# First layer norm: statistics taken in the preparation block, and the sort's edge lists read beside the degrees

**Profiler page.** The page is one execution under the profiler, slowest core; times in us unless marked ns, Lnnn a source line. Parts: engine busy times, 40 slices in busy tenths (PEclk is TensorE's granted clock), DMA queues, the critical chain, the costliest instruction groups (busy, mean ns, idle before and its releaser), DMA issues. The chain is left out here.

```text
span 8230.9 us, 112316 instructions
## 1 busy us (share of the span) xinstructions
PE 4781.1 (58%) x18843; PEld 3445.4 (42%) x18844; DVE 4990.2 (61%) x11504; ACT 2759.3 (34%) x7455; POOL 4689.3 (57%) x4964
## 2 busy tenths in 40 slices
PE   3611355555555557945666666666456666666663
PEld 2511233433333346833444444444334444444442
DVE  6878533333333342166777777777667777777777
ACT  0000244444444422313434443433234343443332
POOL 1000477777777720007777777776077777777751
PEclk7555677777777778976777777777677777777776
DMA  2000233333333330024444444445244444444453
GB/s 62 28 12 0 56 105 105 105 105 105 105 105 105 105 71 13 0 72 133 132 132 132 132 135 134 132 132 117 87 127 135 133 132 132 132 132 132 132 110 97
DMA packets 330145, 833.31 MB, mean 101 GB/s; under 512 B 91700, under 2 KB 159730, under 8 KB 316510
## 3 DMA queue, kind: packets, MB, share of 16 engines
q0 software_dynamic: 234096, 645.74, 29.3%
q1 hardware_dynamic: 89490, 178.63, 6.1%
q10 hardware_dynamic: 6268, 6.40, 0.2%
HBM read 789.78 MB, written 42.27 MB: 101 GB/s over the span
## 5 line engine op out<-in xcount | busy, mean ns | idle before, releaser
L1603 POOL DMA_INDIRECT gat_g_feat<-feat_table,gat_g_idx x3232 | 3079.4, 953 | 1799.1 <-issue 946.5
L1865 PE MATMUL bank<-gat_g_feat,gat_g_hot 128*128 128x260 f32 x6464 | 2286.9, 514 | 920.2 <-DVE gat_g_feat L1764 658.8
L1865 PEld LDWEIGHTS bank<-gat_g_feat,gat_g_hot 128*128 128x128 f32 x6464 | 1553.5, 255 | 1397.1 <-issue 1054.7
L860 POOL DMA_INDIRECT gcn_rows<-y_table,gcn_idx x1616 | 1528.0, 946 | 518.0 <-issue 467.9
L1784 DVE TENSOR_TENSOR acc<-bank,acc 128x260 f32 x3232 | 1376.2, 426 | 588.3 <-PE bank L1865 227.2
L912 PE MATMUL bank<-gcn_rows,gcn_hot 128*128 128x256 f32 x3232 | 1174.8, 527 | 866.6 <-issue 457.9
L1643 ACT ACTIVATE gat_g_dist<-row,rel 128x128 bf16<-128x128 f32 x3232 | 1030.8, 389 | 1671.2 <-PE bank L1865 1659.1
L899 DVE TENSOR_TENSOR acc<-bank,acc 128x256 f32 x1616 | 686.4, 425 | 1354.5 <-PE bank L912 1280.7
L912 PEld LDWEIGHTS bank<-gcn_rows,gcn_hot 128*128 128x128 f32 x3232 | 805.5, 261 | 1235.4 <-issue 748.8
L1764 DVE TENSOR_TENSOR gat_g_feat<-gat_g_feat,bank 128x1024 f32<-128x1024 f32 x808 | 978.4, 1211 | 7.5 <-ACT gat_g_feat L1628 7.5
L884 ACT ACTIVATE gcn_dist<-row,srel 128x128 bf16<-128x128 f32 x1616 | 515.9, 389 | 25.2
(11 more groups left out here) (380 smaller groups left out, 4227.2 us busy)
## 6 DMA issues: line engine op xcount, KB each, us to landing
gat_g_rel_rows<-rel_table SPq DMA_DIRECT2D x104, 1024.0 KB
gat_g_feat<-feat_table,gat_g_idx POOLq DMA_INDIRECT x3232
gcn_rows<-y_table,gcn_idx POOLq DMA_INDIRECT x1616, 2.7
feat_table<-table SPq DMA_DIRECT2D x5, 1300.0 KB, 5.4
feat_table<-acc SPq DMA_DIRECT2D x5, 1300.0 KB, 5.4
y_table<-acc SPq DMA_DIRECT2D x1, 6400.0 KB, 21.0
x_table<-acc SPq DMA_DIRECT2D x1, 6400.0 KB, 20.3
h_table<-h SPq DMA_DIRECT2D x1, 6400.0 KB, 21.2
```

Of the source, the lines that this page charges most:

```text
L860: nc.gpsimd.indirect_dma_start(out=rows[:, s, k], out_offset=None, in_=T.y, in_offset=bass.IndirectOffsetOnAxis(ap=idx[:, s, k:k + 1].bitc ...
L1603: nc.gpsimd.indirect_dma_start(out=feat[:, ring, base + k], out_offset=None, in_=T.feat, in_offset=bass.IndirectOffsetOnAxis(ap=idx[:, q, ...
L1865: nc.tensor.matmul(S.bank[k][:, 0:ROW], hot[:, g % 2, k * P:(k + 1) * P], feat[:, ring, base + g * GROUP + k], start=True, stop=True).then ...
```

**Timings so far.**

| | before |
|---|---|
| median of 3 runs | 8240.88 us (8239.88 to 8242.35) |
| profiled execution, device time | 8232.91 us |
| its span in the profile | 8230.9 us |
| busy in the span: VectorE / TensorE / GpSimd / ScalarE | 4990.2 / 4781.1 / 4689.3 / 2759.3 us |
| mean granted TensorE clock | 0.736 of full speed |

**Reference program.**

```python
def _layernorm(x, axis=-1, eps=1e-05):
    m = jnp.mean(x, axis=axis, keepdims=True)
    v = jnp.var(x, axis=axis, keepdims=True)
    return (x - m) / jnp.sqrt(v + eps)

# first layer, on _layernorm(x)
deg = jnp.zeros((N,), dtype=x.dtype).at[src].add(1.0)
dinv = deg ** (-0.5)
coef = dinv[src_sl] * dinv[dst_sl]
msg = x[dst_sl] * coef[:, None]
agg = jax.ops.segment_sum(msg, src_sl, num_segments=N)
...
x = x + _L0_gnn_ref(_layernorm(x, axis=-1), edge_index, L0_gnn_W, L0_gnn_b)
# then a mixture of experts, two attention layers over the same edges, and a linear layer
```

**Patch.** The `bn_stats` pass over `acc`, the mean and variance, and the square root move into the preparation block, behind the last index computation of VectorE and ahead of its wait for the gathered lines; results stay in two new tiles, `mean0` and `root0`. `scaled_normal` takes the reciprocal, multiplies by `dinv`, and writes the normalised blocks; `arrived` and `moments` are no longer called for this layer norm. `src` and `dst` are read into two new tiles in the degrees block, by SyncE, and the sort builds its keys from there; its own tile `part` is gone.

```diff
@@ -302,6 +305,14 @@
 
                 shape = [P, WPP, P]
                 st.then(V.tensor_copy(bw[:].rearrange("p (j e) -> p j e", e=P), bc(blk[:, :, None], shape)))
+                dve.wait_ge(h_in, 32)
+                with dve.Fori(0, NB // 5) as i:
+                    for k in range(5):
+                        V.bn_stats(flat[:, bass.ds(i * 30 + 6 * k, 6)],
+                                   nodes[:, bass.ds(i * (5 * D) + k * D, D)]).then_inc(stated, 1)
+                dve.wait_ge(stated, NB)
+                mean_and_variance(V, st, stats, S.mean0, S.root0, row_tmp)
+                dve.sem_inc(moved, 1)
                 dve.wait_ge(gathered, 2 * 16 * WPP)
                 st.mark(V.tensor_copy(ls[:], line_i[:, 0, :]))
                 st.then(V.tensor_copy(S.key[:], line_i[:, 1, :]))
@@ -335,6 +346,9 @@
             @block.scalar
             def _(act):
                 load_nodes(act, x, nodes, tail_cleared, h_in)
+                act.wait_ge(moved, 1)
+                nc.scalar.activation(S.root0[:], S.root0[:], ACT.Sqrt).then_inc(moved, 1)
+                act.wait_ge(moved, 2)
 
             @block.tensor
             def _(pe):
@@ -374,7 +388,7 @@
     return blocks
 
 
-def degrees(nc, S):
+def degrees(nc, S, src, dst, raw_in):
 
     ctx, sb, sem = scope(nc, "deg")
     half = BODY // 2
@@ -390,6 +404,11 @@
         total, dved, rooted = sem("total"), sem("dved"), sem("rooted")
         sums = S.bank[0][:, 0:NB]
         with nc.Block() as block:
+
+            @block.sync
+            def _(sp):
+                for to, of in ((S.raw_src, src), (S.raw_dst, dst)):
+                    sp.dma_start(to[0:RAW_P, :], of.rearrange("(p c) -> p c", p=RAW_P)).then_inc(raw_in, 16)
 
             @block.gpsimd
             def _(pool):
@@ -511,6 +530,28 @@
                            ALU.subtract, ALU.mult)
 
 
+def scaled_normal(nc, S, x):
+
+    ctx, sb, sem = scope(nc, "ln0")
+    step = 5
+    with ctx:
+        rstd = sb("rstd", [P, NB])
+        dved, out = sem("dved"), sem("out")
+        with nc.Block() as block:
+
+            @block.vector
+            def _(dve):
+                V = nc.vector
+                st = Steps(dve, dved)
+                st.then(V.reciprocal(rstd[:], S.root0[:]))
+                st.then(V.tensor_tensor(rstd[:], rstd[:], S.dinv[:], ALU.mult))
+                with dve.Fori(0, NB // step) as i:
+                    for k in range(step):
+                        b = i * step + k
+                        normal_block(V, x, b, S.mean0, rstd, x[:, bass.ds(b * D, D)]).then_inc(out, 1)
+                dve.wait_ge(out, NB)
+
+
 def normalise(nc, stage, x, z, scale=None):
 
     ctx, sb, sem = scope(nc, stage)
@@ -536,7 +577,7 @@
 SRC_SHIFT, KEY_BASE, PAD_KEY = 13, 1 << 30, 511.999969482421875
 
 
-def sort_edges(nc, S, T, src, dst):
+def sort_edges(nc, S, T, raw_in):
 
 
 
@@ -554,11 +595,10 @@
     QUAD = 4
     with ctx:
         keys = [sb(f"keys{r}", [P, SF]) for r in range(2)]
-        part = sb("part", [P, RAW_C], I32)
         f_i, bit_i = sb("f_i", [P, CHUNKS], I32), sb("bit_i", [P, CHUNKS], I32)
         signs = [sb(f"sign{n}", [P, CHUNKS]) for n in range(2)]
         flip = sb("flip", [P, TOP + 1, CHUNKS])
-        made, loaded, dved = sem("made"), sem("loaded"), sem("dved")
+        made, dved = sem("made"), sem("dved")
         along, turned, turned_in, across, back, evicted, kept = (
             sem(n) for n in ("along", "turned", "turned_in", "across", "back", "evicted", "kept"))
         by_chunk = lambda r: keys[r][:].rearrange("p (c e) -> p c e", e=P)
@@ -575,9 +615,6 @@
 
             @block.sync
             def _(sp):
-                sp.dma_start(keys[1][0:RAW_P, 0:RAW_C].bitcast(I32), src.rearrange("(p c) -> p c", p=RAW_P)
-                             ).then_inc(loaded, 16)
-                sp.dma_start(part[0:RAW_P, :], dst.rearrange("(p c) -> p c", p=RAW_P)).then_inc(loaded, 16)
                 sp.wait_ge(across, 2 * (TOP + 1))
                 sp.dma_start(T.sorted.rearrange("(c a e) -> a c e", a=P, e=P),
                              by_chunk(at_turn[TOP]).bitcast(I32)).then_inc(kept, 16)
@@ -649,11 +686,11 @@
                         st.then(V.tensor_copy(flip[:, level], now[:]))
                 st.then(V.tensor_copy(flip[:, TOP], signs[(TOP - 1) % 2][:]))
 
-                dve.wait_ge(loaded, 32)
-                raw = keys[1][0:RAW_P, 0:RAW_C].bitcast(I32)
+                dve.wait_ge(raw_in, 32)
+                raw = S.raw_src[0:RAW_P, :]
                 st.then(V.tensor_scalar(raw, raw, SRC_SHIFT, None, ALU.logical_shift_left))
                 st.then(V.tensor_scalar(raw, raw, KEY_BASE, None, ALU.bitwise_or))
-                st.then(V.tensor_tensor(keys[0][0:RAW_P, 0:RAW_C].bitcast(I32), raw, part[0:RAW_P, :], ALU.bitwise_or))
+                st.then(V.tensor_tensor(keys[0][0:RAW_P, 0:RAW_C].bitcast(I32), raw, S.raw_dst[0:RAW_P, :], ALU.bitwise_or))
 
                 change_signs(0, 0, 0, CHUNKS)
                 r = 1
...
@@ -2164,19 +2201,20 @@
             acc = sb("acc", [P, NB * WROW], FP32, edges)
             with ExitStack() as part:
                 S.edges_of = sb("edges_of", [P, NB], FP32, part)
+                S.mean0, S.root0 = sb("mean0", [P, NB], FP32, part), sb("root0", [P, NB], FP32, part)
                 with ExitStack() as one:
                     S.lo_b, S.hi_b = (sb(n, [P, WL], BF16, one) for n in ("lo_b", "hi_b"))
                     with ExitStack() as two:
                         S.src_m, S.key = (sb(n, [P, WL], FP32, two) for n in ("src_m", "key"))
                         prep_edges(nc, S, T, A["src"], A["dst"], A["x"], acc, h_in)
                     chunk_masks(nc, S, T, M)
-                    degrees(nc, S)
+                    S.raw_src, S.raw_dst = (sb(n, [P, RAW_C], I32, one) for n in ("raw_src", "raw_dst"))
+                    degrees(nc, S, A["src"], A["dst"], raw_in)
+                    scaled_normal(nc, S, acc)
+                    start_move(nc, in_dram(T.y), in_sbuf(acc), y_kept)
+                    sort_edges(nc, S, T, raw_in)
                 S.srel, S.dst_i = sb("srel", [P, WL], FP32, part), sb("dst_i", [P, WL], I32, part)
                 S.sblk_row = sb("sblk_row", [1, WL], I32, part)
-                arrived(nc, h_in, 32)
-                normalise(nc, "ln0", acc, acc, S.dinv)
-                start_move(nc, in_dram(T.y), in_sbuf(acc), y_kept)
-                sort_edges(nc, S, T, A["src"], A["dst"])
                 src_windows(nc, S, T)
                 gcn_gather(nc, S, T, acc, y_kept)
             z = ExitStack()
```

More of the change, by code:

```diff
@@ L174, in prep_edges @@
         spread = sb("spread", [P, 2, NB])
+        stats, row_tmp = sb("stats", [P, NB, 6]), sb("row_tmp", [P, NB])
         pads = sb("pads", [8, 2, (EDGE_ROWS * P - E) // 8], I32)
@@ L200, in prep_edges @@
         made, blkout, tail_cleared = sem("made"), sem("blkout"), sem("tail_cleared")
-        compared, row_out, row_made, row_in = (sem(n) for n in ("compared", "row_out", "row_made", "row_in"))
+        compared, row_out, row_made, row_in, stated, moved = (
+            sem(n) for n in ("compared", "row_out", "row_made", "row_in", "stated", "moved"))
+        flat = stats[:].rearrange("p b s -> p (b s)")
         rel_cast, rel_kept = sem("rel_cast"), sem("rel_kept")
@@ L2152, in build @@
         T.sorted, T.sblk = dram("sorted_edges", (SF * P,), I32), dram("src_blk_table", (WL,), I32)
-        h_in, y_kept, x_kept, h_kept, feat_kept = (
+        raw_in, h_in, y_kept, x_kept, h_kept, feat_kept = (
             ctx.enter_context(nc.semaphore(n))
-            for n in ("h_in", "y_kept", "x_kept", "h_kept", "feat_kept"))
+            for n in ("raw_in", "h_in", "y_kept", "x_kept", "h_kept", "feat_kept"))
         constants(nc, S)
```

**Outcome.** The kernel needs nearly the same time, 0.38% less.

The changed kernel took 8209.47 us (median of 6 runs, 8207.51 to 8212.71), the kernel before, run beside it, 8241.24 us (6 runs, 8239.88 to 8243.0): 31.8 us less, ratio 0.9962 with a 95% interval of 0.9952 to 0.9972. The profiled execution took 8211.93 us, its span is 8210.1 us. The profiled execution of the kernel before, 8232.91 us, was shorter than each of its six timed runs, so the spans of the two traces are only 20.8 us apart, and the saving is read from the medians.

A forecast was written before the change was run, and what follows sets the result against it. The prediction took the first 430 us as a chain of blocks behind barriers, where savings by VectorE or loads come off the end: 8240.9 - 19.6 (statistics) - 19.2 (lists) = 8202 us, range 8193 to 8212 us.

The forecast's parts named there:

- The two savings: In the first 430 us: 19.6 us from moving the statistics and 19.2 us from reading the edge lists early.
- The main cause: In the first 430 us, block follows block behind barriers; time VectorE or a load saves there shortens the kernel, 39 us forecast.
- the statistics would be free in preparation: In VectorE's 32.76 us wait for GpSimd's gathers, statistics end near 53 us, 10 us ahead of the gathers.
- 22.2 us from `dinv` to the first normalised block would shrink to 2.6 us: Before the layer norm's writes, only barrier, reciprocal, multiplication and loop start remain, which takes away about 19.6 us.
- the lists, read beside the degrees, would be there in time: At the sort's first work on the keys, the 19.2 us wait behind the store of `y_table` goes.
- should come off the end: In the first 430 us, whatever VectorE or a load saves was to shorten the whole kernel: 19.6 and 19.2 us.
- the statistics' 19.6 us: Between `dinv` and the first normalised block, the time taken away by moving the statistics, subtracted whole from the kernel's 8240.9 us.
- The way named for a slower kernel: First gather stage, 2046 us: new tiles shift addresses, a 2.7% slower pace costs 55 us, ending at 8257 us; slower 0.02.

**Why the prediction was right, and where it missed.**

The prediction was 8202 us with a range of 8193 to 8212 us; 8209.47 us were measured, 31.8 us less where 39 were forecast. The two savings are where the forecast put them. The time falls in the range only near its upper end, as 7 us of the forecast saving did not reach the end.

**The main cause held: work that VectorE did on the critical chain was moved into a wait where it had nothing to do, and loads that VectorE waited for were made early.** For the statistics this is shown by moving them, within the same block, behind the wait for GpSimd's gathers: they then cost 18 us there again, and the kernel took 8219.44 us, only 14.7 us less than the kernel before, where the change as it stands took 30.7 to 31.8 us off. For the lists it is shown by that part alone: 19.3 us less, with VectorE's 19.2 us of waiting ahead of the keys gone.

**That the statistics would be free in preparation** held. They ran from 33.18 to 49.61 us, mean and variance were done at 51.44 us, and VectorE still waited 12.86 us for the gathers. The forecast had said an end near 53 us; its own terms, 34 + 16.4 + 1.8, give 52.2. GpSimd's gathers were not held up.

**That 22.2 us from `dinv` to the first normalised block would shrink to 2.6 us** held, and was 2.05 us: 20.1 us saved at that point.

**That the lists, read beside the degrees, would be there in time** held, but not because VectorE alone is busy there, as the forecast has it. From 335 to 350 us of the kernel before TensorE was busy for 13.10 us and VectorE for 13.19 us; what was idle is the DMA engines, with a share of 0.00.

**The step that failed is the one that saving on this chain "should come off the end" in full**, with the statistics' 19.6 us carried to the end unchanged. At the sort, 37.2 us had been won in the traces, by which time the loop that writes the normalised blocks had already become 1.3 us slower (17.50 instead of 16.24 us). Most of the rest went in the first attention gather, a later stage of 1616 indirect DMAs whose code the change does not touch. GpSimd's indirect DMAs have a median of 946 ns in some executions and of 949 ns in others. With traces of equal pace set against each other, the lead was still 36.6 to 36.8 us at the start of that gather and 30.1 to 30.9 us at its end: it took 2050.8 us where it had taken 2044.1, and 2054.0 where it had taken 2048.3. Of the 6.7 us, 5.3 lie in the DMA instructions themselves: those that overlap in time with VectorE's writing of one tile of that stage took 1002 ns on average instead of 979, the others 948 ns as before.

The loss came with the statistics' part: alone it took 10.9 us off, where 19.6 were forecast. This part also drops two blocks of the program ahead of the normalisation. With these put back empty, it took 19.4 us off; the loop of the layer norm was back at 16.23 us, the gather at 2044.2 us, and the overlapping DMAs at 978 ns. So the term of the sum for the statistics was right at its own place, and some 8 us of it were lost behind: 1.3 in the loop, 6 to 7 in the gather. That they come back with the blocks is shown. What it is about the blocks, the place of the loops in the program, the barriers, the semaphore, or only another moment at which two engines meet, stays open: with the statistics moved behind the wait and the blocks dropped as in the change, the same gather took 2049.0 us, and the second one, of the same code, 2045.2 us where it had taken 2048.4.

**The way named for a slower kernel**, a slower first gather stage because of shifted tiles, pointed at the right kind of thing in the wrong stage and with the wrong size. From first to last issue the first gather stage took 2019.0 us before and 2019.3 us after at equal pace (the 2046 us of the forecast hold the idle time ahead of the first issue too); the first attention gather lost 0.3%, not 2.7%. With the empty blocks the tiles of the statistics were as without them, and the loss was gone, so these tiles alone were not its cause.

**What to carry to other kernels.**

Look for an engine on the critical chain that waits for another one's work, and ask which later work of that engine already has its data: it is worth its whole time there. Put a line behind the wait, the statistics were worth nothing: that kernel saved 14.7 us, and the early loads alone saved 19.3. A load that a later stage needs should be started where no store is ahead of it and a stage's work covers it. When blocks are added or dropped, set the long loops behind them side by side before the saving is credited: here an untouched loop of 2 ms took back a third of what one part had won.

**What the runs showed that was not expected.**

- The pace of GpSimd's indirect DMAs differs from one execution to the next: a median of 946 ns in four traces and of 949 ns in the other four, with the kernel before and the kernel after once on each side. The two traces of the kernel before, 946 and 949 ns, differ by 8241.8 - 8230.9 = 10.9 us of span; a comparison of two traces that are not of one pace would have blamed or credited the change for that.
- The same loop of 50 instructions ran in 16.23 to 16.24 us with the old blocks ahead of it and in 17.50 us without them; the extra time lies at the turns between its passes of five, where instructions start 376 and then 354 ns apart in most passes, instead of 323.
- A gather of 1616 indirect DMAs took 2044 us or 2051 us at the same median of one DMA. The extra time is spread over the stage and lies in some 30 more DMA instructions of over 1 us, 122 instead of 91; two thirds of those 122, 83, overlap with VectorE's writing of one tile. A median hides that; the sum of the durations (1542.9 instead of 1537.6 us) shows it.
